# Attention values of an MLA and FP4-FFN layer: one query half in split precision with VectorE, the other in f32 through column-tiled matmuls

**Profile.** One profiled execution on the slowest core, in us unless ns is written; L12 is line 12 of the kernel. 1 busy time (PEld: TensorE's weight loads), 2 busy tenths in 40 slices (PEclk: granted clock), 3 DMA queues, 4 the chain that ended last, 5 costly groups with the idle time before them and its releaser, 6 DMA issues.

```text
span 1541.7 us, 37082 instructions
## 1 busy us (share of the span) xinstructions
PE 1317.2 (85%) x12241; PEld 923.9 (60%) x12241; DVE 1320.6 (86%) x3515; ACT 1044.0 (68%) x2195; POOL 1260.7 (82%) x1973
## 2 busy tenths in 40 slices
PE   6488878889888988888888889888988898988786
PEld 4256556566666666666666666656656566666554
DVE  3168767999999899998999889998999899999886
ACT  3368768777777767776777767777777677666511
POOL 3059889998999889997999788988999799999700
PEclk7679989999999999998999999999999999899965
DMA  2210021002100121002110021001110021000000
GB/s 70 68 41 16 17 56 44 9 17 70 45 20 19 31 60 42 5 23 60 40 30 23 21 56 51 12 23 47 51 33 9 7 70 51 12 9 8 12 14 13
DMA packets 58675, 50.40 MB, mean 33 GB/s; under 512 B 15621, under 2 KB 43078, under 8 KB 58488
## 3 DMA queue, kind: packets, MB, share of 16 engines
q1 hardware_dynamic: 58488, 48.03, 11.6%
HBM read 10.04 MB, written 4.19 MB: 9 GB/s over the span
## 4 chain that ended last, share of the span: by engine, by line
DVE 42%; PE 27%; POOL 11%; issue 11%; ACT 5%; SPq 3%; DMA 1%; ACTq 0%; DVEq 0%; POOLq 0%
DVE pair_max L842 11%; POOL prob_lo L551 10%; PE rowmax_ps L1254 6%; PE scores_ps L1270 5%; DVE prob_lo L849 4%; PE values_ps L1287 2%; PE values_ps L1289 2%; DVE xq L339 2%; DVE quant_x L330 2%; DVE quant_x L335 2%; DVE ctx_sum L863 2%; DVE quant_x L325 2%; PE values_ps L1314 2%; ACT prob L663 2%; DVE quant_x L306 2%
## 5 line engine op out<-in xcount | busy, mean ns | idle before, releaser
L551 POOL TENSOR_TENSOR prob_lo<-prob 128x256 f16<-128x256 f32 x1878 | 1202.5, 674 | 175.9 <-ACT prob L663 174.3
L663 ACT ACTIVATE prob<-scores_ps 128x512 f32<-128x512 f32 x1024 | 608.7, 600 | 248.2 <-PE scores_ps L1270 246.6
L1270 PE MATMUL scores_ps<-cq,kk 100*128 100x512 f32 x1024 | 530.7, 519 | 6.8 <-DMA cq<-shift_lo 5.2
L842 DVE CUSTOM_DVE_ANT_0 pair_max<-rowmax_ps,above 128x512 f32<-128x512 f32 x512 | 346.2, 676 | 123.8 <-PE rowmax_ps L1254 84.7
L1287 PE MATMUL values_ps<-cval,prob 128*128 128x65 f16 x4096 | 349.1, 198 | 44.1 <-DVE prob_lo L849 40.4
L1287 PEld LDWEIGHTS values_ps<-cval,prob 128*128 128x128 bf16 x4096 | 283.6, 100 | 169.8 <-issue 126.5
L1289 PE MATMUL values_ps<-cval,prob_lo 128*128 128x65 f16 x4096 | 343.8, 197 | 0.0
L604 ACT ACTIVATE above<-rowmax_ps 128x512 f32<-128x512 f32 x512 | 305.0, 596 | 10.3 <-PE rowmax_ps L1254 10.3
L1289 PEld LDWEIGHTS values_ps<-cval,prob_lo 128*128 128x128 f16 x4096 | 286.3, 100 | 0.8
L1254 PE MATMUL rowmax_ps<-kk,cq 98*128 98x512 f32 x512 | 233.7, 456 | 56.2 <-DVE row_max L842 55.3
L1270 PEld LDWEIGHTS scores_ps<-cq,kk 100*128 100x128 f32 x1024 | 203.6, 199 | 55.0 <-issue 15.2
(11 more groups left out here) (224 smaller groups left out, 1902.4 us busy)
## 6 DMA issues: line engine op xcount, KB each, us to landing
kk<-stage_hi SPq DMA_DIRECT2D x128, 66.0 KB
kk<-stage_hi SPq DMA_DIRECT2D x128, 64.0 KB
kk<-stage_lo SPq DMA_DIRECT2D x128, 64.0 KB
kk_diff<-stage_hi SPq DMA_DIRECT2D x64, 66.0 KB
x_in<-in_L_attn_h_t_dram SPq DMA_DIRECT2D x8, 512.0 KB, 4.8
x_res<-in_L_attn_h_t_dram SPq DMA_DIRECT2D x64, 64.0 KB, 1.9
out_dram<-y SPq DMA_DIRECT2D x64, 64.0 KB
cq<-cq SPq DMA_DIRECT2D x8, 392.0 KB
```

The costliest lines, as they stand in the source:

```text
L551: low = pool.tensor_tensor(prob_lo[:, r, part], prob[:, r, part], prob_hi[:, r, part], ALU.subtract)
L663: nc.scalar.activation(prob[:, r, :], scores_ps[u % 2][:, :], ACT.Exp).then_inc(prob_ready, 1)
L842: nc.vector.tensor_tensor_reduce(out=pair_max[:, :], in0=rowmax_ps[1][:, :], in1=above[:, j % 2, :], scale=1.0, scalar=LOWEST, op0=ALU.add ...
L1270: mm(to[:, :], kk[h][:, t * P:(t + 1) * P], cq[par][h % 2][:, cols(half)], start=True, stop=True)\
```

**Timings so far.**

| what | before |
| --- | --- |
| median time | 1532.53 us |
| profiled execution: time, span | 1543.57 us, 1541.7 us |
| busy over the span: PE, DVE, ACT, POOL | 85%, 86%, 68%, 82% |
| mean granted clock of TensorE | 0.911 |
| chain that ended last, by engine | DVE 42%, PE 27%, POOL 11%, issue 11%, ACT 5% |
| scores begun in 600 to 776 us / in 140 to 260 us (batch 0) | 127 / 99 |
| start to start of the value matmuls in a run of 16 | 0.03 us |

**Computes.**

```python
# x: (8, 1024, 128); 8 heads; D_K = 128, D_C = 32, D_HR = 32; weights all f32
x = x + attention(layernorm(x)); x = x + ffn(layernorm(x))
# attention
c_q = h_t @ W_DQ + b_DQ;  c_kv = h_t @ W_DKV + b_DKV
q = concat(c_q @ W_UQ + b_UQ, c_q @ W_QR + b_QR)       # per head
k = concat(c_kv @ W_UK + b_UK, h_t @ W_KR + b_KR)      # the second part shared by the heads
v = c_kv @ W_UV + b_UV
o = softmax(q @ k.T / sqrt(160)) @ v;  return o @ W_O + b_O
# ffn: every operand of a product goes through blockwise FP4 (blocks of 16)
return fp4_linear(silu(fp4_linear(x, w_gate)) * fp4_linear(x, w_up), w_down)
```

**Patch.** A step now takes the query half by its parity. Half 0 (even steps) keeps the split: VectorE makes all 8 low tiles, GpSimd none. Half 1 (odd steps) keeps the f32 probabilities: f32 matmuls with the latent values (padded to 64 columns) as the stationary operand, the tiles of keys alternating between the two halves of the array's columns; each output is a transposed 64x512 context. VectorE copies that out, four f32 matmuls turn it back and add both column halves, and VectorE normalizes. Value matmuls now run in groups of four tiles, at steps 2 and 10 (split) and 4 and 12 (f32). Each half has a ring of six tiles in place of a shared one of eight. Some scratch shares memory with the context tiles, loads of the setup move, and the projections of the next batch change bank and step.

```diff
-    NRING = 8
-    RUSES = NSTEP // NRING
-    LAG = 4
+    NRING = 6
+    GROUP = 4
+    FW = 2 * DC
...
-                        if u not in vector_tiles(b, h):
-                            pool.wait_ge(prob_ready, NSTEP * n + u + 1)
-                            for part in (slice(0, HALF // 2), slice(HALF // 2, HALF)):
-                                low = pool.tensor_tensor(prob_lo[:, r, part], prob[:, r, part], prob_hi[:, r, part], ALU.subtract)
-                            low.then_inc(prob_lo_gpsimd, 1)
...
+            def exponentials(n, u):
+                if u % 2:
+                    tile, ring, used = whole_tile(n, u), NRING, whole_used
+                else:
+                    tile, ring, used = split_tile(n, u), 0, split_used
+                if tile >= NRING:
+                    act.wait_ge(used, tile - NRING + 1)
+                nc.scalar.activation(prob[:, ring + tile % NRING, :], scores_ps[u % 2][:, :], ACT.Exp).then_inc(prob_ready, 1)
...
+            def normalize_split(n, h, par):
...
+            def move_context(n):
+
+                dve.wait_ge(whole_used, NT * (n + 1))
+                nc.vector.tensor_copy(ctx_t[:, :], values_ps[1][:, :]).then_inc(ctx_moved, 1)
+
+            def normalize_whole(n, h, par):
+
+                chain_h.begin(dve, n)
+                chain_h.n = 1
+                dve.wait_ge(ctx_turned, n + 1)
+                acc = values_ps[1][:, 0:4 * FW].rearrange("p (s c) -> p s c", c=FW)
+                chain_h.link(nc.vector.reciprocal(row_sum_inv[:, 1, :], acc[:, :, DC]))
+                nc.vector.tensor_tensor(context[par][:, 4:8, h * DC:(h + 1) * DC], acc[:, :, 0:DC],
+                                        row_sum_inv[:, 1, :].unsqueeze(2).to_broadcast([P, 4, DC]),
+                                        ALU.mult).then_inc(values_used[1], 1)
...
                     def probe_step(u):
-                        if u - 3 in vector_tiles(b, h):
-                            probabilities_low(n, u - 3)
                         ahead, k = (u + PLEAD) // NSTEP, (u + PLEAD) % NSTEP
                         if k % 2 and not (last and h + ahead >= H):
                             probe_max(n + ahead, h + ahead, k)
+                        if u == 1 and not (b == 0 and h == 0):
+                            probabilities_low(n - 1, NSTEP - 2)
+                        if u % 2 and u > 1:
+                            probabilities_low(n, u - 3)
...
-                half, t = u // NT, u % NT
+                half, t = u % 2, u // 2
...
+            def split_values(b, h, first, par):
+
                 n = b * H + h
...
+                if first == 0:
+                    pe.wait_ge(values_used[0], n + 1)
+                pe.wait_ge(prob_lo_ready, NT * n + first + GROUP)
+                for t in range(first, first + GROUP):
+                    r = (NT * n + t) % NRING
+                    for s in range(4):
+                        blk, to = slice(s * P, (s + 1) * P), values_ps[0][:, s * CW:(s + 1) * CW]
+                        mm(to, prob_hi[:, r, blk], cval[par][:, t, 0:CW], start=(t == 0 and s == 0), stop=False,
+                           skip_group_check=True)
+                        last = mm(to, prob_lo[:, r, blk], cval[par][:, t, 0:CW], start=False, stop=(t == NT - 1),
+                                  skip_group_check=True)
+                    last.then_inc(split_used, 1)
+
+            def whole_values(b, h, first, par):
+
+                n = b * H + h
+                if first == 0:
+                    pe.wait_ge(values_used[1], n + 1)
+                pe.wait_ge(prob_ready, NSTEP * n + 2 * (first + GROUP))
+                for t in range(first, first + GROUP):
+                    k, r = t % 2, NRING + (NT * n + t) % NRING
+                    mm(values_ps[1][k * FW:(k + 1) * FW, :], c_full[par][:, t, :], prob[:, r, :],
+                       start=(t < 2), stop=(t >= NT - 2)).then_inc(whole_used, 1)
+
+            def turn_values(n):
+                pe.wait_ge(ctx_moved, n + 1)
+                for k in range(4):
+                    last = mm(values_ps[1][:, k * FW:k * FW + W], ctx_t[:, k * P:(k + 1) * P], both_halves[:, :], start=True, stop=True)
+                last.then_inc(ctx_turned, 1)
...
-                        if u % 2:
-                            for v in (u - LAG - 1, u - LAG):
-                                if v >= 0:
-                                    values(b, h, v, par)
-                                elif not (isinstance(b, int) and b == 0 and h == 0):
-                                    values(*((b, h - 1) if h > 0 else (b - 1, H - 1)), NSTEP + v, par if h > 0 else nxt)
+                        if u in (2, 4) and not (isinstance(b, int) and b == 0 and h == 0):
+                            head = (b, h - 1) if h > 0 else (b - 1, H - 1)
+                            (split_values if u == 2 else whole_values)(*head, GROUP, par if h > 0 else nxt)
+                        if u == 8 and not (isinstance(b, int) and b == 0 and h == 0):
+                            turn_values(n - 1)
+                        if u == 10:
+                            split_values(b, h, 0, par)
+                        if u == 12:
+                            whole_values(b, h, 0, par)
```

More of the change, by code:

```diff
@@ L106, in mla_fp4_ffn_kernel @@
     LOWS = 2 * len(GROUPS)
-    KK_SLOTS = {(5, 0): 0, (5, 2): 1, (6, 0): 2, (6, 2): 3, (7, 0): 4, (7, 2): 5}
-    KK_SLOTS_LATE = {(0, 0): 6, (0, 2): 7, (1, 0): 8}
-    TILES, TILES_FIRST_BATCH, TILES_LAST_HEAD = (7,), (3, 7, 11), tuple(range(1, NSTEP - 3, 2))
+    KK_SLOTS = {(5, 0): 0, (5, 2): 1, (6, 0): 2, (7, 0): 3, (7, 2): 4}
+    KK_SLOTS_LATE = {(0, 0): 5, (1, 0): 6, (1, 2): 7, (2, 0): 8}
     assert 2 * LAT == P and D == P and DK == P and NT * P == S and H == NT
@@ L189, in mla_fp4_ffn_kernel @@
         cq = [[sb(f"cq{i}_{k}", [QK + 2, S], F32R) for k in range(2)] for i in range(2)]
-        c_full = sb("c_full", [P, NT, DC])
+        c_full = [sb(f"c_full{i}", [P, NT, FW]) for i in range(2)]
         cval = [sb(f"cval{i}", [P, NT, CW + 1], F16) for i in range(2)]
@@ L204, in mla_fp4_ffn_kernel @@
         prob_hi = prob[:, :, :].bitcast(BF16).rearrange("p r (n two) -> p r n two", two=2)[:, :, :, 1]
-        ctx_sum = sb("ctx_sum", [P, 2, 4, DC])
+        ctx_sum = sb("ctx_sum", [P, 4, DC])
+        ctx_t = sb("ctx_t", [P, HALF])
         row_sum_inv = sb("row_sum_inv", [P, 2, 4])
         context = [sb(f"context{i}", [P, NT, H * DC]) for i in range(2)]
+        wqr = context[0][0:W, 0:4, :].rearrange("p j (h d) -> p (j h) d", d=P)
+        head_t = context[1][:, 0:7, :].rearrange("p j d -> p (j d)")[:, 0:H * (2 * W + P)].rearrange("p (h d) -> p h d", h=H)
+        absorb_f = context[0][:, 4:6, :].rearrange("p j d -> p (j d)")[:, 0:H * W].rearrange("p (h d) -> p h d", h=H)
         x_res = sb("x_res", [P, 2, D])
@@ L259, in mla_fp4_ffn_kernel @@
         scores_ready, prob_ready = sem("scores_ready"), sem("prob_ready")
-        prob_lo_gpsimd, prob_lo_vector = sem("prob_lo_gpsimd"), sem("prob_lo_vector")
-        prob_used = [sem(f"prob_used{i}") for i in range(NRING)]
+        prob_lo_ready = sem("prob_lo_ready")
+        split_used, whole_used = sem("split_used"), sem("whole_used")
+        ctx_moved, ctx_turned = sem("ctx_moved"), sem("ctx_turned")
         values_used = [sem(f"values_used{i}") for i in range(2)]
@@ L276, in mla_fp4_ffn_kernel @@
         N_DOWN_W, N_UP_W, N_FFN_W = 10, 10, 5
-        N_CONSTS = 13
+        N_CONSTS = 20
         W_TURNED = 3 * DC + 2
@@ L359, in tile_of, with split_tile, whole_tile @@
             return bb, j, b * H + h - NT - back
[L361 to L374, removed]
+        def split_tile(n, u):
+            return n * NT + u // 2
+        def whole_tile(n, u):
+            return n * NT + u // 2
         def in_stage(b, h, stage):
@@ L418, in _ @@
             load(up_w_loaded, wuv[DC:DC + 1, :], row(b_UV))
[L419 to L423, removed]
             load(up_w_loaded, wo[:, :, :], W_O.rearrange("(h p) n -> p h n", p=P))
@@ L432, in _ @@
             load(ffn_w_loaded, wdown_raw[:, :], w_down)
+            sp.wait_ge(consts_ready, N_CONSTS)
+            for k in range(2):
+                at = slice(k * LAT + DC, (k + 1) * LAT)
+                load(up_w_loaded, wqr[0:DC, :, at], W_QR.rearrange("r (h d) -> r h d", h=H))
+                load(up_w_loaded, wqr[DC:W, :, at], row(b_QR).rearrange("a (h d) -> a h d", h=H))
             for signal, n in ((down_w_loaded, N_DOWN_W), (up_w_loaded, N_UP_W), (ffn_w_loaded, N_FFN_W)):
@@ L508, in _ @@
             load_x(1)
-            for s in range(6):
+            for s in range(5):
                 load_kk(0, s)
@@ L545, in batch @@
                     n = b * H + h
-                    for u in range(NSTEP):
-                        r = u % NRING
-                        if u not in vector_tiles(b, h):
-                            pool.wait_ge(prob_ready, NSTEP * n + u + 1)
```

(127 more changed lines are left out.)

42 lines of the change are left out of this document (17 added, 25 removed).

**Effect.** Slower: a run takes 8.2% more time than it did.

The changed kernel takes 1660.12 us (median of 4 runs, 1654.69 to 1667.08), the kernel before 1534.69 us beside it: a ratio of 1.0818 (95% interval 1.0765 to 1.0871), 8% slower. The profiled execution of the changed kernel spans 1654.9 us at a mean granted clock of 0.954 (0.911 before): it was granted more, so a lower clock is not the reason.

What follows compares the result with a forecast made beforehand. With GpSimd freed, VectorE was taken to bound a head: about 20.4 us of work plus 1.5 of waits, 21.9. Fifty-six heads at 0.1 us less and 16 us in batch 0 take about 22 us off 1532: 1510, range 1460 to 1650.

Steps and rivals of the forecast that it cites:

- three more microseconds of TensorE: TensorE, per head: 64 value matmuls (2.0 us) go, f32 ones (about 4.5) and turning (0.6) come; its waits hold the 3 us.
- the 21.9 that was forecast: Steady stretch: a head takes 21.9 us, VectorE's about 20.4 us of work plus some 1.5 us of waits; 22.0 before.
- some 1.5 us of waits: VectorE in the steady stretch: its waits per head, added to about 20.4 us of work.
- VectorE's low tiles: VectorE makes seven more a head, each about 0.69 us with GpSimd quiet; eight less the old one add 4.5 us.
- The forecast's VectorE sum: VectorE per head: 20.0 us, plus 4.5 low tiles, plus 0.7 copy, less 0.4 reduction, less about 4.0 FP4 and normalization; given as 20.4.
- The overlap of the column halves: TensorE's f32 matmuls for half 1: if the two column halves overlap, the eight cost about 4.5 us a head.
- The feared way to slower: f32 column halves run one after the other, VectorE waits for probes: head 24.5 to 25 us, about 1690 us; slower overall 0.38.
- Batch 0: First batch, without FFN: GpSimd was the limit at about 19 us a head, 17 in reach, saving 16 us over eight heads.

**Why the prediction was wrong.**

Its forecast was 1510 us; the kernel took 1660.12 us, 125 us more than before where 22 less were forecast.

**The main cause: TensorE's f32 matmuls for half 1 (the query half kept in f32) lie on the path almost in full.** A head's value matmuls took TensorE about 4.0 us before (128 starts 0.031 us apart). Now the split half takes 2.0, the two f32 groups 2 x 1.87 = 3.7 and the turning of the context 0.8: 6.5 us, 2.5 more, and a head grew by 2.1 us, from 22.0 to 24.1. Runs that changed only these groups give the price. With half 1 in a single pass of 16-bit operands (its low parts left out), in the same places, a group took 0.64 us in place of 1.94 and the kernel 1512.92 us; with the column halves kept from overlapping a group took 3.65 us and the kernel 1858.33 us (one run). Per head that is 2.6 us less and 3.4 us more in TensorE's stream, and 2.3 us less and 3.1 us more of time: nine tenths, both ways. In the single-pass run TensorE's value work was back at about 4 us a head, and the kernel was 1.5% faster than before (two runs), with VectorE making the low tiles and GpSimd idle: with TensorE's work as before, that part of the change does not lose.

The same is seen in TensorE's busy and idle time (600 to 800 us, before 600 to 776 us; a head is 16 exponentials):

| kernel | head, us | TensorE busy | TensorE idle |
| --- | --- | --- | --- |
| before | 22.0 | 19.5 | 2.5 |
| changed | 24.1 | 21.6 | 2.4 |
| half 1 in a single pass | 21.6 | 19.3 | 2.3 |
| column halves not overlapping | 27.4 | 24.9 | 2.4 |
| f32 groups of two tiles | 23.2 | 21.3 | 1.9 |
| subtraction for a quarter of the queries | 22.9 | 21.2 | 1.6 |
| both of these | 22.5 | 21.2 | 1.4 |

With the f32 work made cheaper or dearer the busy time moves and the idle time stays; with the order or VectorE's work changed it is mostly the idle time that moves.

**The step that failed: three more microseconds of TensorE, "which TensorE's waits can hold".** By the forecast's own figures they did not fit: TensorE worked 19.5 us of a head of 22.0, and 3 more make 22.5, over the 21.9 that was forecast. And the idle time was not given up: it was 2.5 us a head and stayed at 2.4, so the growth of the busy time, 2.1 us, is the growth of the head. One part of it, the wait for VectorE's row maxima, did mostly vanish (82 us on the weight loads and 47 us on the matmuls behind them over 52 heads, which overlap; 27 and 5 us over 53 heads after). Other waits stood in its place: before the groups of split matmuls for the last low tile 55 us, where it had been 18, and some 25 us each for a transposed FFN tile and for the residual sum. The partner of that step is the forecast's "some 1.5 us of waits" of VectorE in a head. They came to 4.7 us: VectorE waited 223 us for probes (the matmuls that give a coming head's row maxima) and for ScalarE's pass over them, where it had waited 45. The chain that ended last had 53% on TensorE and 26% on VectorE, for 27% and 42% before.

**The order of the stream was left out.** A group of four f32 tiles holds back the next probes, and TensorE may be only one pair of steps ahead. With the groups cut to two tiles at four places the kernel took 1626.55 us: 34 us, about a quarter of the loss. A theory that the groups' placing was all of it fell with this run.

**VectorE's low tiles were sized well, and cost something still.** A low tile is the f32 probabilities less their upper 16 bits; 0.69 us a tile was forecast for this subtraction on VectorE, 0.68 measured. The forecast's VectorE sum has a slip: 20.0 + 4.5 + 0.7 - 0.4 - 4.0 is 20.8 us of a head, not 20.4, and with its 1.5 us of waits a head would have taken 22.3, longer than before. That 19.3 was measured is in part luck: the FP4 and normalization steps fell by 4.4 us by their rows, not 4.0, and the rows overlap more (all of VectorE's rows add up to 22.8 us of a head before and 23.1 after, while the busy time went from 20.0 to 19.3). The FP4 steps came out as short as in the tail of the kernel before, where GpSimd is nearly idle (one subtraction took 753 ns before, 519 after, 520 in that tail). The Trainium skill, SBUF — State Buffer, section "Who interferes with whom", says that a VectorE instruction with two SBUF inputs contends with a GpSimd instruction that reads SBUF; the trace agrees, with 753 and 519 ns for the same subtraction. What was missed is that a split group now waits for VectorE in stream order. With the subtraction cut to a quarter of the queries the kernel took 1572.67 us, 87 us less for 3.2 us less VectorE work a head: four tenths of it came back, more than half of that through the waits ahead of the split groups (8.1 us in 200, then 1.5). So 70% of the loss of 125 us came back from this side too: what the two edits give back is not made of shares that add up to the loss. The f32 half with the low tiles left on GpSimd was not run, so how much the low tiles cost against the kernel before is open.

**The overlap of the column halves was right.** Four f32 tiles took 1.94 us when neighbours used different halves of the columns and 3.65 us when they used the same. The Trainium skill, TensorEngine Tiling (Array Packing), section "Key Properties", says that different tiles can run in parallel; the trace agrees, with that factor of 1.9. The eight f32 tiles were put at 4.5 us a head and took 3.7, the turning at 0.6 and took 0.8. The feared way to slower (no overlap, VectorE waiting for its probes, a head of 24.5 to 25 us, about 1690 us) came in its effect without its condition: with the overlap a head took 24.1 us and VectorE waited for its probes. Without the overlap it was sized too kindly, as that run took 1858.33 us.

**Batch 0 went the other way.** 17 us a head was forecast from 19, on the thought that GpSimd set it; it took 20.6. GpSimd was the busiest there (104.84 of 120 us), but TensorE was close behind (101.36), and it grew to 111.35.

With the short low tiles and the cut groups together the kernel still took 1554.36 us, TensorE busy 94% and VectorE 75%. Which of TensorE's remaining waits could be moved was not tried.

**What to carry to other kernels.**

Add the new work to an engine's busy time first, and compare the sum with the time that is forecast. Then, an engine's idle share is room only where the new work can stand: ask at which place of its stream it waits, for whom, and whether the new work is there. When two engines run in lockstep and both are near 90%, relieving one by loading the other moves the limit; price the load one to one unless a run shows otherwise. To find which half of a two-part change lost, keep the order and the places and make one part's instruction cheaper or dearer: three sizes of one group gave the price here, which the shares of busy time could not.

**What the runs showed of the hardware that was not expected.**

Two f32 tiles at a time are not half of four: a group of two took 1.01 us from its start to the next start, a group of four 1.87, so cutting the groups cost 0.15 us for every four tiles. A group of two in the run that cut them:

```profile
607.66 1.08 PE L1318 MATMUL values_ps<-prob,c_full 128*64 128x512 f32 x4 [0.56 <-ACT hq_t L628]
608.67 0.50 PE L1291 MATMUL scores_ps<-cq,kk 100*128 100x512 f32 x1
```

Some groups ran in part at the lower of TensorE's two clock levels. In one, TensorE had been idle for 1.99 us, waiting for the context tile at the turn of a batch; the granted clock then averaged 0.72 from 634 to 640 us, with 0.50 (1.2 GHz) from 635 to 637 us, and the group took 3.37 us where its neighbours took 1.94:

```profile
633.94 0.41 PE L1330 MATMUL miscB<-ident,context 128*128 128x128 f32 x2 [1.99 <-DVE context L858]
...
634.95 3.37 PE L1318 MATMUL values_ps<-prob,c_full 128*64 128x512 f32 x8
```

Seven of 108 groups of the changed kernel between 300 and 1580 us took 2.8 to 3.6 us, at a mean granted clock of 0.52 to 0.68; five of them followed a wait for that tile, two did not. Together they are about 9 us longer than at 1.94, and over 600 to 800 us the mean granted clock was 0.97 (0.94 before), so this is a small part of the loss.
